# Local attention: cosine and sine parts of a rotation summed in PSUM by accumulating transposes

## The diff under test

The cosine part `RC` gets a second buffer, as the sine part has. The addition on DVE is gone. PE transposes both parts into the same PSUM columns: the cosine part with `start`, the sine part accumulating on it. The PE then waits for both parts of q, or of k, instead of for the sum, and the cosine of tile T waits until the transposes of tile T-2 are done.

```diff
-                RC, RSN = tb("w_rc", [P, 2 * INNER]), tb("w_rs", [P, 2, 2 * INNER])
+                RC, RSN = tb("w_rc", [P, 2, 2 * INNER]), tb("w_rs", [P, 2, 2 * INNER])
@@ DVE
                         def cosines(T, m, n):
+                            if n == 0:
+                                past(e, S["rT_psum"], 2 * (T - 1))
                             e.wait_ge(S["qk_ready"], 2 * T + n + 1)
-                            e.tensor_tensor(RC[:, n * INNER:(n + 1) * INNER].rearrange("p (h c) -> p h c", c=FD),
+                            e.tensor_tensor(RC[:, m % 2, n * INNER:(n + 1) * INNER].rearrange("p (h c) -> p h c", c=FD),
...
-                        def rotate(T, m):
-                            e.wait_ge(S["rc_ready"], 2 * T + 2)
-                            e.wait_ge(S["rs_ready"], 4 * T + 4)
-                            e.tensor_tensor(RSN[:, m % 2, :], RC[:, :], RSN[:, m % 2, :], ALU.add).then_inc(S["r_ready"], 1)
...
                             prep(3, lambda T, m: cosines(T, m, 1))
-                            prep(3, rotate)
                             pair(2, evac)
@@ PE
                         def turn_rotated(T, m, n):
-                            e.wait_ge(S["r_ready"], T + 1)
+                            e.wait_ge(S["rc_ready"], 2 * T + n + 1)
+                            e.wait_ge(S["rs_ready"], 4 * T + 2 * n + 2)
                             if n == 0:
                                 past(e, S["v_ready"], T)
                             else:
                                 e.wait_ge(S["rT_ready"], 2 * T + 1)
                             for c4 in range(NC):
-                                ins = e.transpose(ps[:, VBANK, c4 * P:(c4 + 1) * P],
-                                                  RSN[:, m % 2, n * INNER + c4 * P:n * INNER + (c4 + 1) * P], ident[:, :])
+                                part = slice(n * INNER + c4 * P, n * INNER + (c4 + 1) * P)
+                                for term in (RC, RSN):
+                                    ins = e.matmul(ps[:, VBANK, c4 * P:(c4 + 1) * P], term[:, m % 2, part], ident[:, :], is_transpose=True,
+                                                   start=(term is RC), stop=(term is RSN))
                             ins.then_inc(S["rT_psum"], 1)
```

## The program it belongs to

```python
HEADS, DIM_HEAD, WINDOW = 8, 64, 64; INNER = 512
h = shift_token(x)
q, k, v = jnp.split(h @ wqkv, 3, axis=-1)      # to heads
q = l2norm(q) * qs
k = l2norm(k) * ksc
# rotary_xpos
q = q * cos * scale + rotate_half(q) * sin * scale
k = k * cos / scale + rotate_half(k) * sin / scale
o = local_attention(q, k, v)                   # softmax over a window of at most 65 earlier keys
x = x + o @ wo
```

## Where the time went without the edit

| | before |
|---|---|
| median of 3 runs | 2119.52 us |
| the profiled execution's own time | 2115.32 us |
| its span | 2113.5 us |
| PE busy | 1636.0 us (77%) |
| DVE busy | 1675.7 us (79%) |
| ACT busy | 1396.8 us (66%) |
| GpSimd busy | 1149.4 us (54%) |
| mean granted TensorE clock | 0.917 |

### Profiler output for the unedited kernel

How to read it: one execution, slowest core, us unless ns; L and a number is a source line. 1 busy time by engine, 2 the same in 40 slices (tenths; PEclk the granted TensorE clock), 3 DMA queues, 4 the chain that set the end, 5 groups by cost and what they waited for, 6 DMA issues and landing times. The chain is left out here.

```text
span 2113.5 us, 44750 instructions
## 1 busy us (share of the span) xinstructions
PE 1636.0 (77%) x11768; PEld 1217.4 (58%) x11768; DVE 1675.7 (79%) x4420; ACT 1396.8 (66%) x4344; POOL 1149.4 (54%) x1560
## 2 busy tenths in 40 slices
PE   3888888881899999796999998866666666666476
PEld 2666666660566666583666666664455455555365
DVE  4887777775899998545999996656699999999744
ACT  2988788884687777634777876546755555555545
POOL 1665565661577767104776764000189899999500
PEclk9999999995899999997999999988888888889788
DMA  5000000000000000000000000000233444334001
GB/s 157 18 2 2 2 2 2 1 2 0 1 1 0 0 0 1 1 0 0 2 0 0 0 0 2 1 0 4 86 139 142 152 144 153 145 139 159 20 12 40
DMA packets 28876, 80.90 MB, mean 38 GB/s; under 512 B 6868, under 2 KB 19264, under 8 KB 20416
## 3 DMA queue, kind: packets, MB, share of 16 engines
q1 hardware_dynamic: 28736, 79.44, 10.6%
HBM read 76.81 MB, written 2.62 MB: 38 GB/s over the span
## 5 line engine op out<-in xcount | busy, mean ns | idle before, releaser
L1571 PE MATMUL ps<-Y,ident 128*128 128x256 f32 x1024 | 293.0, 445 | 164.8 <-POOL Y L1455 98.9
L1571 PEld LDWEIGHTS ps<-Y,ident 128*128 128x128 f32 x1024 | 222.7, 225 | 231.4 <-POOL Y L1455 111.8
L760 POOL TENSOR_SCALAR w_probs<-w_probs,w_sum 128x192 f32<-128x192 f32 (+1 forms) x512 | 244.5, 496 | 190.8 <-DVE w_sum L894 190.6
L1497 ACT ACTIVATE ps<-m_dt,m_A 128x255 f32 (+1 forms) x512 | 213.3, 462 | 202.0 <-DVE ps L1528 134.3
L442 POOL TENSOR_SCALAR a_probs<-a_probs,a_sum 128x256 f32<-128x256 f32 x512 | 243.3, 495 | 168.2 <-DVE a_sum L544 168.0
L1449 POOL TENSOR_TENSOR Y<-m_bcb,m_du 128x1024 f32<-128x1024 f32 x128 | 301.1, 2369 | 31.2 <-PE ps L1571 30.5
L811 ACT ACTIVATE w_probs<-w_scores,w_min 128x192 f32<-128x192 f32 (+1 forms) x512 | 212.2, 417 | 100.5 <-DVE w_min L888 99.5
L483 ACT ACTIVATE a_probs<-a_scores,a_min 128x256 f32<-128x256 f32 x512 | 253.6, 501 | 19.2 <-DVE a_min L538 19.2
L538 DVE CUSTOM_DVE_ANT_0 a_scores<-ps,a_dist 128x256 f32<-128x256 f32 x512 | 186.5, 420 | 58.2 <-PE ps L622 32.5
L750 POOL TENSOR_TENSOR w_rs<-w_qk,w_xpos 128x256 f32<-128x256 f32 x256 | 207.3, 840 | 33.0 <-DVE w_qk L864 30.6
L1528 DVE TENSOR_TENSOR_SCAN ps<-ps,Y 128x1024 f32<-128x1024 f32 x96 | 219.7, 2289 | 3.1
(11 more groups left out here) (181 smaller groups left out, 3848.8 us busy)
## 6 DMA issues: line engine op xcount, KB each, us to landing
m_bcb<-m_bc_rows SPq DMA_DIRECT2D x64, 1024.0 KB, 4.6
X<-in_x SPq DMA_DIRECT2D x4, 512.0 KB, 6.6
out_x<-X SPq DMA_DIRECT2D x8, 256.0 KB, 2.3
w_qkv<-in_wqkv SPq DMA_DIRECT2D x2, 768.0 KB, 4.5
a_copies_in<-in_copies SPq DMA_DIRECT2D x1, 1024.0 KB, 7.2
g_w<-in_w SPq DMA_DIRECT2D x2, 341.0 KB
a_rope<-in_rope SPq DMA_DIRECT2D x1, 512.0 KB, 3.8
w_wo<-in_wo SPq DMA_DIRECT2D x2, 256.0 KB, 4.9
```

The costliest lines, as they stand in the source:

```text
L760: e.tensor_scalar(pr, pr, SM[:, m, s, j:j + 1], 1.0, ALU.mult, ALU.mult).then_inc(S["n_ready"], 1)
L1497: e.activation(decay(k)[:, n * SEQ + 1:(n + 1) * SEQ], DT[:, ch, bass.ds(i, 1), 1:SEQ].rearrange("p a s -> p (a s)"), ACT.Exp, scale=A[:, ...
L1571: ins = e.matmul(ps[:, ABANK + m, ch * SEQ:(ch + 1) * SEQ], ident[:, :], HB[:, k % NH, n, :], start=(k == 0 and n == 0), stop=(k == NPC - ...
```

## A guess before measuring

With PE and DVE nearly full, PE's added transposes were taken to lengthen the tile: 0.84 - 0.30 - 0.07 = 0.47 us, times 64 = 30, taken as 32 for ACT's delay; 2119.5 + 32 = 2151.5 us. Predicted 2151, range 2124 to 2172.

## On the chip

Slower: a run takes 1.6% more time than it did.

| | before | after |
|---|---|---|
| median | 2120.06 us (4 runs) | 2152.24 us (4 runs, 2150.08 to 2157.95) |
| ratio | 1 | 1.0164, 95% interval 1.015 to 1.0178 |
| span of the profiled execution | 2113.5 us | 2150.1 us |
| DVE busy in the span | 1675.7 us | 1601.4 us |
| PE busy in the span | 1636.0 us | 1687.0 us |

The account below looks back on a forecast made before the run.

Parts of the forecast that it names:

- What sets the time: Window-attention tiles: PE and DVE both nearly full, PE's added transposes lengthen the tile; slower, chance 0.79.
- The add is worth 0: DVE ahead of the w_probsT copy: the removed 1.23 us add mostly becomes waiting for PE, so nothing counted.
- The price of the transposes, 0.84 us a tile: PE, each tile: eight added transposes at about 0.105 us each cost 0.84 us.
- What PE hides, 0.37 us a tile: PE, each tile: added work fills existing waits, 0.30 us for the norm and 0.07 us for w_kT.
- The 0.30 us a tile of waiting for the norm on DVE: PE before the w_yg transpose: 8.5 us of waiting in 28 tiles can hide 0.30 us a tile.
- the 0.07 us that was to come out of PE's wait for w_kT on ACT: PE before the scores: half of 4.0 us of waiting can hide 0.07 us a tile.
- a later copy of q on ACT: ACT's w_qT copy and the exponentials behind it are delayed, raising the added time from 30 to 32 us.
- The sum: Both window-attention layers: 0.47 us a tile times 64 is 30 us, taken as 32 us with ACT's delay.
- DVE pacing the loop: Rival: lengths, move and norm start earlier, gaining perhaps 0.3 us a tile net, about 2100 us; chance of faster 0.13.

## Looking back

### Why the prediction was right on the whole, and where it missed

**What sets the time.** The kernel became 32.2 us slower, 2120.1 to 2152.2 us, because PE got eight more transposes a tile and could hide only a third of them, while the add that DVE lost had not been on the path. The prediction (2151 us) said both: PE (57.4 of 60 us busy) and DVE (55.3) were nearly full, the transposes would lengthen the tile and the removed add would give back nothing. Doing each half alone shows it. With the transposes doubled and the add kept the kernel took 2149.0 us (ratio 1.0158, 29.4 us more than before) and 10.58 us a tile, against 10.60 and 10.64 in the two layers with the whole change and 10.02 and 10.05 before. With the add gone and no transposes added (the sine part left out of them) it took 2119.3 us (ratio 1.0005) and 10.02 us a tile.

**The add is worth 0.** The argument was that DVE's copy of w_probsT, the next item in its order, waits for transposes on PE that start late, and the reduction behind it for squares that come late from the projection. With the add gone alone, DVE waited 34.4 us in 28 tiles ahead of that copy, 1.23 us a tile, as long as the add had taken.

**The price of the transposes, 0.84 us a tile.** Slightly low. Four, eight and twelve in a row took 0.42, 0.86 and 1.29 us of weight loading, so each further one costs 0.109 us and eight 0.87 us. The figure of 273 ns in the profile, the busy time of one overlapping transpose, would have given 2.2 us a tile and 140 us. The Trainium skill, in the page "TensorE: Matmul & The Clock Gate", section "Part 4: PE-mode transpose", gives about 275 ns for a bf16 transpose in a kernel's context. The traces here agree with that as a duration (273 ns, f32), but the 0.109 us between starts is what a queue of them costs here.

**What PE hides, 0.37 us a tile.** This step was too high, and one of its two terms had the wrong sign: eight transposes priced at 0.87 us lengthened the tile by 0.58 to 0.60 us, so 0.27 to 0.29 us was hidden. The 0.30 us a tile of waiting for the norm on DVE was filled whole: 8.5 us in 28 tiles before, no such row after. But the 0.07 us that was to come out of PE's wait for w_kT on ACT did not come: that wait grew from 4.0 to 6.2 us. The prediction had named the reason, a later copy of q on ACT, and gave it 2 us in all. With only q's transposes doubled the wait reached 8.7 us and the four cost 0.39 of their 0.44 us a tile (2139.1 us). Its trace shows why: in about every second tile PE's scores wait for ACT's copy of k, ACT works without a gap from its copy of q to that one, and q's transposes come ahead of both, so they are on the path there although PE idles behind them. Adding k's transposes to q's then cost only 0.16 us more, as PE does them while ACT is busy.

**The sum.** Predicted 0.47 us a tile, times 64, plus 2: 32 us. Measured in the steady stretches 0.58 to 0.60 us a tile, which would be 37 to 38 us if all 64 tiles cost that; over both layers 31.8 us. Two things that the prediction does not have lie between. In the traces the kernel before got the full TensorE clock late in its first layer (granted clock 0.83 in the 20 us that begin 25 us after its entry, 1.00 in the changed kernel), which cost it about 3 us. The rest, some 3 us, goes with the filling and emptying of the pipeline, where a tile costs less than 0.58 us more. So a term per tile that was a fifth too low met a count of tiles that was too high and a clock that was not thought of: the mechanism was right, the closeness of the total, 32 against 32.2 us, is in good part luck.

**The rivals.** DVE pacing the loop, with about 2100 us, is refuted by the run with the add gone. The accumulation costs nothing that shows: with both transposes writing instead of adding, the tile took the same 10.60 us. Nor does the second buffer with its new wait: alone it took 2120.7 us (ratio 1.0003).

**How busy shares misled.** Over the whole span DVE was the busier engine (79% against 77%). The Trainium skill, in the page "Perfetto Trace Analysis", section "Identifying the Most-Contended Engine", says to judge VectorE by occupancy and TensorE by the share of weight loading or by FLOPs rather than by its matmul busy share. In the steady stretch before that rule sets DVE's 55.25 of 60 us against 40.39 for weight loads and names DVE. The runs decide otherwise: 1.23 us a tile taken from DVE changed nothing, and 0.87 us given to PE cost 0.58. What told it was the place of the add: the copy behind it needs transposes of PE that were not ready sooner.

### What to carry to other kernels

In a pipeline whose engines are all nearly full, follow the removed instruction to the next one on its engine and ask what that one waits for otherwise. If it waits for the engine that receives the work, the trade costs the whole added work, less what that engine's own waits can take up. Count an added PE operation at the distance between starts in a run of like ones, not at its busy time. And do not subtract a wait as slack before checking whether the added work delays the engine that is waited for: the same number of transposes cost 0.39 us ahead of ACT's copy of q and 0.16 us behind it.

### What the runs showed of the hardware

- f32 transposes of 128 x 128 that follow each other start 0.109 us apart at the granted clock 1.00 and read 272 to 273 ns each. Switching between two source tiles, and adding into the same PSUM columns directly behind the transpose that wrote them, leaves the distance at 0.109 us.
- The granted clock stayed at 1.00 in the steady stretches with 8, 16 and 24 such transposes a tile.
- At the start of a layer, where PE is partly idle, the clock came up sooner in the kernels with more transposes. In the 20 us that begin 25 us after the entry the granted clock was 0.83 in four of the six layers traced with 8 transposes a tile and 1.00 in two, 1.00 in all six with 16, 0.91 and 1.00 with 12, and 1.00 in both with 24. Each kernel was traced once, so it is not shown that the added transposes are the cause. Where the clock came late it cost about 3 us.
- PE's idle time in the profile is not all of its room. PE read 57.4 of 60 us before, so 0.44 us a tile idle, and 59.7 with sixteen more transposes, 0.05 us a tile idle. Yet of the 1.74 us at which those are priced 0.53 us was hidden, so some 0.14 us a tile of it went into time that had read as busy.
